# A chunk released, weighed and summed by halves, a node step's lump cut in two, and 528 edge columns summed beside 272 scattered

## The chip, the cores and the metric

The kernel runs on one core of a Trainium2 chip. The metric is the time of one execution on the device in microseconds (us); less is better. Values shown for a kernel are medians over its runs.

## What is computed

Four layers of a graph network run one after the other on 6250 nodes with 256 features and 100,000 edges, sorted by destination. Each layer ends in `x = layernorm(x + layer(x))`.

1. A graph attention layer with 8 heads: for each edge `exp(leaky_relu(s_src[src] + s_trg[dst]))` weighs the projected row of the source, and rows and weights are summed by destination.
2. Two SAGE convolutions: `mean of x[src] by dst @ W_l + b_l + x @ W_r`, each with a layer norm and relu.
3. A second attention layer, 8 heads of 64 features and then one of 256, summed by source: `segment_sum(exp(-leaky_relu(score)) * h[dst], src)`, with layer norm and elu.
4. A third attention layer with 4 heads of 64 and self loops.

So six times in the program a table row is gathered for each edge, possibly weighed, and summed by node.

## The kernel before

**Preparation.** For each of the two orders (by destination, by source) every edge gets a slot: a lane (partition) and a tile of 128 edges, so that a tile's edges all end in one block of 128 nodes. The edges stand as 800 columns of 125 each. For the order by destination a slot's content is brought to its place in two ways side by side. 512 columns (`SUMMED = CB * (LOOP_A + LOOP_B)`, 16 for each of 7 + 25 turns) are summed on TensorE: VectorE builds `tiles` (line 165), ScalarE `lanes`, TensorE multiplies them (line 560). During the last 25 turns VectorE also ranks the edges by source, two blocks of nodes in a turn (`rank_two`, one of its scans is line 682). The other 288 columns (`EC - SUMMED`) are scattered to memory by GpSimd, one indirect DMA for each (line 468). SyncE reads them back when all have landed, and VectorE combines both (`decode_slots`, from line 196). Then the first slots are loaded and the first edge phase starts.

**Edge phases.** A phase works on chunks of C = 4 tiles, 128 edges each. There are 208 chunks in the order by destination (phases 1, 2, 3, 6) and 220 by source (phases 4, 5). Phases 2 and 3 sum without weights (the two SAGE layers) and build the slots by source beside it (`HalfBuild`); phase 4 has rows of 520 floats, the others of 256 to 265. A group of G tiles ends in one block: G = 1 by destination (GC = 4 groups in a chunk), G = 2 by source (GC = 2). The engines each run the same list of chunks and meet by semaphores:

- GpSimd (`pool`) gathers the rows of chunk n with four indirect DMAs (line 999) into one of R buffers: R = 5 by destination, 4 in phase 4, 8 in phase 5. It first waits until the sums of chunk n - R have left the buffer (`summed`).
- VectorE adds TensorE's sums of chunk n - 2 to `acc` (line 1226), weighs the rows of chunk n (lines 1214, 1216), tells TensorE with `weighted`, builds `turned` for chunk n + 2 (line 1185), scores chunk n + 1 (from line 1198, where it waits for the rows), and in phases 2 to 4 builds the one-hot matrices (line 1168; ScalarE does it in the others, lines 1039 and 1042). In phase 4 ScalarE weighs one tile of the four (line 1019, `act_weighted`).
- TensorE (`pe`) takes, in its program's order, `sums(n - 1)` (line 1112) and then `own_scores(n + 2)` (line 1091), which waits for `turned`. Each group's last matmul increments `summed`. A sum waits for one of SUMS banks (3 to 6) that VectorE has emptied (`added`).

**Node steps.** From phase 2 on the nodes whose sums are complete are finished beside the gathers, a batch of 7 blocks in each turn of the chunk loop (30 or 32 chunks; 7 batches, of which the last runs after the phase's last chunk). A batch's work is cut by hand into slots, two for each chunk; `yield from at.to(33)` puts what follows into slot 33. `SageOut` is phase 3's: means and first products, normalisation, relu on ScalarE, then in slot 33 one addition of x1 and seven `bn_stats`, a second normalisation, a second product with 512 columns, and stores by SyncE.

## Time and profile before

| | us |
|---|---|
| median of 3 runs | 8205.78 (8199.59 to 8214.57) |
| the profiled execution | 8226.54 |
| its span, first to last instruction | 8224.1 |
| busy: TensorE | 6113.0 (74%) |
| busy: VectorE | 5986.3 (73%) |
| busy: GpSimd | 5447.9 (66%) |
| busy: ScalarE | 3890.6 (47%) |

The mean granted clock of TensorE is 0.829 of full speed. Busy shares are means over stages with different limits: of GpSimd's 5447.9 us, 5064.8 are the 5088 gathers, which all lie in the six edge phases. PE is TensorE, PEld its weight loads, DVE VectorE, ACT ScalarE, POOL GpSimd, SP SyncE; a q behind the name is the engine's queue that issues DMAs or waits.

### The profile page before, as it was taken

The numbers are of one execution on the slowest core, as the hardware profiler recorded it, in microseconds if no ns is written. First come the engines' busy times: TensorE is split into PE (matmuls) and PEld (weight loads), VectorE is DVE, ScalarE is ACT, GpSimd is POOL, SyncE is SP. The second block draws the span as 40 slices with busy tenths as digits, with TensorE's granted clock in tenths as the row PEclk, the third lists the DMA queues.
The fourth block names the chain that finished last, engine by engine and source line by source line (L and its number), as shares of the span: only waits on it lengthen the run. The fifth ranks groups of instructions, "written<-read, shape, count | busy, mean of one in ns | idle before, by whom it ended". The sixth has DMA issues, their size and how long they took to land. (4 is left out here: it accounts for less than half of the span.)

```text
span 8224.1 us, 145756 instructions
## 1 busy us (share of the span) xinstructions
PE 6113.0 (74%) x28965; PEld 3967.9 (48%) x28966; DVE 5986.3 (73%) x16638; ACT 3890.6 (47%) x10781; POOL 5447.9 (66%) x5385
## 2 busy tenths in 40 slices
PE   3685888884777876888885888888676776678886
PEld 2343555553555553555553344444455554455554
DVE  9996777766776775777775888788566665578887
ACT  1585444433665653555552444444344544344443
POOL 0576777770777775767772766677477776477775
PEclk6897777776999997999997989889777777677676
DMA  2002555562444444444454777678455557455555
GB/s 80 1 1 45 135 135 135 134 120 70 112 118 118 114 121 87 117 135 118 116 124 125 218 198 198 194 202 202 111 144 149 144 149 132 105 152 141 142 147 111
DMA packets 719731, 1048.56 MB, mean 127 GB/s; under 512 B 303180, under 2 KB 519756, under 8 KB 718924
## 3 DMA queue, kind: packets, MB, share of 16 engines
q0 software_dynamic: 281600, 792.78, 37.8%
q1 hardware_dynamic: 437324, 247.03, 11.8%
q8 instruction: 261, 4.28, 0.2%
q14 instruction: 546, 4.47, 0.2%
HBM read 969.66 MB, written 69.30 MB: 126 GB/s over the span
## 5 line engine op out<-in xcount | busy, mean ns | idle before, releaser
L999 POOL DMA_INDIRECT rows<-table,slots x5088 | 5064.8, 995 | 2250.2 <-issue 1483.6
L1112 PE MATMUL ps_sum<-rows,onehot 128*128 128x256 f32 (+3 forms) x10176 | 3669.2, 511 | 771.3 <-DVE acc L1226 309.5
L1112 PEld LDWEIGHTS ps_sum<-rows,onehot 128*128 128x128 f32 x10176 | 2216.6, 231 | 1702.7 <-issue 849.3
L1226 DVE TENSOR_TENSOR acc<-acc,ps_sum 128x256 f32 (+3 forms) x4208 | 1882.5, 447 | 929.6 <-PE ps_sum L1112 439.2
L1091 PE MATMUL ps_own<-sall,turned 128*128 x7776 | 579.1, 172 | 541.2 <-DVE turned L1185 534.5
L1091 PEld LDWEIGHTS ps_own<-sall,turned 128*128 128x128 bf16 x7776 | 473.9, 99 | 941.2 <-issue 839.6
L1039 ACT ACTIVATE apart<-iota_row,slots 128x128 f32<-128x128 f32 x2544 | 807.4, 388 | 7.6 <-issue 0.3
L1025 ACT ACTIVATE raw<-score 128x32 f32<-128x32 f32 (+1 forms) x440 | 96.6, 219 | 1336.0 <-DVE score L1203 1335.8
L285 PE MATMUL ps_part_half<-tiles_half,lanes_half 128*128 128x440 f16 x3200 | 700.4, 364 | 23.5 <-DVE tiles_half L165 21.7
L1216 DVE TENSOR_TENSOR rows<-rows 128x256 f32<-128x256 f32 x1664 | 697.2, 420 | 4.1 <-issue 3.4
L173 ACT ACTIVATE dist_half<-iota_row,neg_lane_by_src 128x128 f32<-128x128 f32 x1600 | 510.8, 390 | 399.9 <-PE ps_part_half L285 366.5
L177 ACT ACTIVATE lanes_half<-dist_half,code_by_src,neg_code_by_src 128x128 f32<-128x128 f32 x1600 | 659.0, 482 | 44.8
L1198 DVE TENSOR_TENSOR mine<-ps_own,rows 128x32 f32<-128x32 f32 (+2 forms) x856 | 149.4, 175 | 693.1 <-DMA rows<-table,slots 369.1
L165 DVE TENSOR_SCALAR tiles_half<-iota,tile_by_src 128x440 f16<-128x440 f16 x1600 | 508.9, 359 | 0.3
L285 PEld LDWEIGHTS ps_part_half<-tiles_half,lanes_half 128*128 128x128 f16 x3200 | 324.6, 102 | 326.2 <-issue 50.6
L1042 ACT ACTIVATE onehot<-apart,ones 128x512 f32<-128x512 f32 x636 | 459.1, 722 | 20.6
L1019 ACT ACTIVATE rows<-rows,raw 128x64 f32<-128x64 f32 x1760 | 443.4, 334 | 19.4 <-issue 15.1
L1168 DVE TENSOR_TENSOR onehot<-iota_row,slots 128x512 f32<-128x512 f32 x636 | 435.7, 685 | 21.6 <-PEq L942 13.3
L468 POOL DMA_INDIRECT scattered_by_dst<-acc x288 | 380.8, 1322 | 102.4 <-issue 102.4
L1216 DVE TENSOR_TENSOR rows<-rows,raw 128x512 f32<-128x512 f32 x660 | 435.7, 687 | 1.6 <-issue 1.3
L560 PE MATMUL sums_p<-tiles_p,lanes_p 128*128 128x416 f16 x2048 | 379.9, 341 | 60.3 <-DVE tiles_p L165 44.0
L1025 ACT ACTIVATE rows<-score,neg_bound 128x32 f32<-128x32 f32 x208 | 67.3, 324 | 602.7 <-DVE score_max L1207 602.7
(337 smaller groups left out, 5693.9 us busy)
## 6 DMA issues: line engine op xcount, KB each, us to landing
rows<-table,slots POOLq DMA_INDIRECT x5088
near<-nodes_by_src SPq DMA_DIRECT2D x440, 128.0 KB
near<-nodes_by_dst SPq DMA_DIRECT2D x416, 128.0 KB
acc<-table SPq DMA_DIRECT2D x147, 128.0 KB
slots<-slots_by_dst SPq DMA_DIRECT2D x832, 4.0 KB
table<-rows_sage_out SPq DMA_DIRECT2D x49, 260.0 KB
x<-acc SPq DMA_DIRECT2D x98, 128.0 KB
acc<-x SPq DMA_DIRECT2D x98, 128.0 KB
```

Source lines behind the costliest of these rows:

```text
L165: return dve.tensor_scalar(tiles, at_tile, edge.tile[:, bass.ds(col, 1)], None, ALU.is_equal)
L173: last = act.activation(dist[:, k, :], m.iota_row[:], ACT.Abs, bias=edge.neg_lane[:, bass.ds(col + k, 1)])
L177: last = act.activation(lanes[:, k, :], dist[:, k, :], ACT.Relu, bias=edge.code[:, bass.ds(col + k, 1)], scale=edge.neg_code[:, bass.ds(co ...
L285: last = pe.matmul(self.ps[part][:, 0:HALF[1]], part_of(self.lanes[:, u % 2, :, :], k, part), self.tiles[:, u % 2, k, :], start=False, sto ...
L999: pool.indirect_dma_start(rows[:, u % R, j, :], None, T, bass.IndirectOffsetOnAxis(ap=slots[:, u % S, j, 0:1], axis=0)).then_inc(m.gathere ...
L1019: last = act.activation(r, r, ACT.Copy, scale=raw[:, u % 2, j, h:h + 1])
L1039: last = act.activation(apart[:, j, :], m.iota_row[:], ACT.Abs, bias=nodes[:, u % S, j, 1:2], scale=-1.0)
L1042: act.activation(onehot[:, u % RO, :, :], apart[:], ACT.Relu, bias=m.ones[:, 0:1], scale=-1.0).then_inc(m.onehot_built, 1)
L1091: last = pe.matmul(ps_own[u % 2][:, j * 8:j * 8 + own], turned[:, u % 2, j * P:(j + 1) * P], own3[:, bass.ds(blocks[j // G], 1), k, :], st ...
L1112: last = pe.matmul(ps_sum[(GC * u + q) % SUMS][:, 0:summed_cols], onehot[:, u % RO, G * q + j, :], rows[:, u % R, G * q + j, 0:summed_cols ...
L1216: return dve.tensor_tensor(r, r, wide(w.rearrange("p (h w) -> p h w", w=1), [P, heads, hw]), ALU.mult)
L1226: dve.tensor_tensor(place, place, ps_sum[(GC * u + q) % SUMS][:, 0:summed_cols].rearrange("p (b w) -> p b w", b=1), ALU.add).then_inc(m.ad ...
```

## The change

The loop of columns gets a turn more (528 columns summed, 272 scattered). GpSimd waits for half of a chunk's sums before each pair of its gathers, with an increment of `pool_passed` ahead of each pair. VectorE increments `weighted` twice for a chunk, and TensorE waits for the first half ahead of its first group and for the second half, with ScalarE's tile, ahead of the group in the middle. In `SageOut` the addition of x1 and the moments are done in parts of four and three blocks over slots 33 to 35, and all later work of the batch lies two slots later.

```diff
@@ -34,7 +34,7 @@
 CG = 4
 CGROUPS = EC // CG
 CB = 16
-LOOP_A, LOOP_B = 7, 25
+LOOP_A, LOOP_B = 7, 26
 COUNTS = NB // LOOP_A
 SUMMED = CB * (LOOP_A + LOOP_B)
 EP = N_EDGES // EC
@@ -989,13 +989,13 @@
                 def body(i, count):
                     for u in range(count):
                         n = U * i + u
-                        if not below(n, R):
-
-                            pool.wait_ge(m.summed, g0 + GC * (n - R + 1))
-
                         pool.wait_ge(m.slots_in[u % S], in_slots(i, u))
-                        pool.sem_inc(m.pool_passed, 1)
                         for j in range(C):
+                            if j % 2 == 0:
+                                if not below(n, R):
+
+                                    pool.wait_ge(m.summed, g0 + GC * (n - R) + (j + 2) // G)
+                                pool.sem_inc(m.pool_passed, 1)
                             pool.indirect_dma_start(
                                 rows[:, u % R, j, :], None, T,
                                 bass.IndirectOffsetOnAxis(ap=slots[:, u % S, j, 0:1], axis=0)).then_inc(m.gathered[u % R], 16)
@@ -1095,16 +1095,19 @@
 
                 def sums(n, i, u):
                     if weights:
-                        pe.wait_ge(m.weighted, w0 + n + 1)
                         if act_onehot:
                             pe.wait_ge(m.onehot_built, c0 + n + 1)
-                        if act_tiles:
-                            pe.wait_ge(m.act_weighted, at["act_weighted"] + n + 1)
                     else:
                         pe.wait_ge(m.onehot_built, c0 + n + 1)
                         pe.wait_ge(m.gathered[u % R], in_rows(i, u))
                     for q in range(GC):
                         k = GC * n + q
+                        if weights and q == 0:
+                            pe.wait_ge(m.weighted, 2 * (w0 + n) + 1)
+                        if weights and q == GC // 2:
+                            pe.wait_ge(m.weighted, 2 * (w0 + n) + 2)
+                            if act_tiles:
+                                pe.wait_ge(m.act_weighted, at["act_weighted"] + n + 1)
                         if not below(k, SUMS):
 
                             pe.wait_ge(m.added, g0 + k - SUMS + 1)
@@ -1192,7 +1195,7 @@
                     dve.wait_ge(m.gathered[u % R], in_rows(i, u))
                     if mode == "neg" and not below(n, 2):
 
-                        dve.wait_ge(m.weighted, w0 + n - 1)
+                        dve.wait_ge(m.weighted, 2 * (w0 + n - 1))
                         if act_tiles:
                             dve.wait_ge(m.act_weighted, at["act_weighted"] + n - 1)
                     yield m.vec_step, step_of(dve.tensor_tensor(r, found[:, :, 0:heads], rows[:, u % R, :, feat:feat + heads], ALU.add))
@@ -1259,8 +1262,9 @@
                             dve.wait_ge(m.exped, w0 + n + 1)
                             for j in range(C - act_tiles):
                                 last = weigh(u, j)
+                                if j in (C // 2 - 1, C - act_tiles - 1):
+                                    last.then_inc(m.weighted, 1)
                                 next(adds, None)
-                            last.then_inc(m.weighted, 1)
                             rest_of(adds)
                             if not last_two:
                                 build_turned(n + 2, i, u + 2)
@@ -2168,8 +2172,9 @@
 
 
     name = "sage_out"
+    parts = ((0, 4), (4, SB))
     banks, products, stores, loads, uses_scores = 3, 2, 2, 2, True
-    vec, act_steps, hops, hops_back, for_pe, folds = 13, 0, 3, 3, 2, 2
+    vec, act_steps, hops, hops_back, for_pe, folds = 14, 0, 3, 3, 2, 2
 
     def make(self):
         Sage.make(self)
@@ -2222,7 +2227,7 @@
         self.may_load(sp, b)
         self.load_rows(sp, blks, st["h"], self.m.T[2], D)
         self.load_rows(sp, blks, st["x1"], self.m.T[1], D)
-        yield from at.to(42)
+        yield from at.to(44)
         self.store_rows(sp, blks, st["z"], self.m.x2, 0, b)
         yield from at.to(56)
         self.store_taken(sp, blks, st["rows"], self.m.T[3], 1, b, 1)
@@ -2230,7 +2235,7 @@
     def pe(self, b):
         pe, m, at, st, F = self.engine["pe"], self.m, Slots(), self.st, 2 * D
         yield from self.mean_products_pe(pe, b, at)
-        yield from at.to(38)
+        yield from at.to(40)
         pe.wait_ge(m.step_fold_taken, self.at["fold"] + 2)
         pe.wait_ge(m.step_pe, self.at["pe"] + self.for_pe * b + 2)
 
@@ -2238,7 +2243,7 @@
             self.chain(pe, st.ps_z, 16, st["xT"][:, k % 2, :], 2, self.w2, F)
             return self.chain(pe, st.ps_y, F, st["xT"][:, k % 2, :], 2, self.w2)
 
-        yield from self.turn_and_multiply(pe, at, 38, self.p(b, 1), halves(st["z"]), products)
+        yield from self.turn_and_multiply(pe, at, 40, self.p(b, 1), halves(st["z"]), products)
 
     def act(self, b):
         act, at, st = self.engine["act"], Slots(), self.st
@@ -2249,9 +2254,9 @@
         yield from at.to(32)
         a.take_over()
         a.hand_over(act.activation(st["z"][:], st["z"][:], ACT.Relu))
-        yield from at.to(35)
+        yield from at.to(37)
         root(act, st, a)
-        yield from self.copy_turned(act, at, 39, self.p(b, 1), 2)
+        yield from self.copy_turned(act, at, 41, self.p(b, 1), 2)
 
     def dve(self, b):
         dve, m, at, st, F = self.engine["dve"], self.m, Slots(), self.st, 2 * D
@@ -2265,16 +2270,23 @@
         yield from at.to(33)
         v.take_over()
         self.loaded(dve, b)
-        v.settled(dve.tensor_tensor(z[:], z[:], x1[:], ALU.add))
+        added = []
+        for n in range(len(self.parts) + 1):
+            yield from at.to(33 + n)
+            if n < len(self.parts):
+                lo, hi = self.parts[n]
+                added.append(v.tick(dve.tensor_tensor(z[:, lo:hi, :], z[:, lo:hi, :], x1[:, lo:hi, :], ALU.add)))
+            if n > 0:
+                v.tock(added[n - 1])
+                for k in range(*self.parts[n - 1]):
+                    last = dve.bn_stats(st["stats"][:, k, :], z[:, k, :])
+        v.settled(last)
         self.used(dve)
-        for k in range(SB):
-            last = dve.bn_stats(st["stats"][:, k, :], z[:, k, :])
-        v.settled(last)
-        yield from at.to(34)
+        yield from at.to(36)
         step_chain(dve, v, st)
-        yield from at.to(36)
+        yield from at.to(38)
         step_inverse(dve, v, st)
-        done = v.tick((yield from step_scale(dve, st, at, 36, z)))
+        done = v.tick((yield from step_scale(dve, st, at, 38, z)))
         v.tock(done)
         dve.memset(st["mark"][:, 0:1], 0.0).then_inc(m.step_pe, 1)
         self.made(dve.memset(st["mark"][:, 2:3], 0.0))
@@ -2282,7 +2294,7 @@
         blks = self.blocks(dve, "dve", b)
         sall = m.sall[m.scores_in ^ 1]
         for k in range(SB):
-            yield from at.to(41 + 2 * k)
+            yield from at.to(43 + 2 * k)
             if k == 0:
                 self.stored(dve, b, 1)
             dve.wait_ge(m.step_product, p + k + 1)
```

`Side.tick` lets an instruction increment the engine's own semaphore and returns the value; `tock` waits for it. `settled` is both at once.

## Rows read from the trace of the kernel before

**Rows 1.** Busy time by stretch: preparation's scatters, then the six edge phases.
```profile
265.00:747.00 482.00, 381.26 (x2057) 195.46 (x2057) 421.52 (x842) 362.74 (x1008) 380.24 (x288) 0.95 0.07 1
772.00:1834.00 1062.00, 854.53 (x4118) 604.14 (x4119) 753.59 (x2462) 461.57 (x1238) 807.85 (x832) 0.76 0.56 133
...
2052.00:3115.00 1063.00, 822.72 (x3751) 554.73 (x3750) 750.86 (x2094) 618.68 (x1655) 808.46 (x832) 0.95 0.43 116
3184.00:4325.00 1141.00, 946.30 (x4194) 613.95 (x4194) 829.86 (x2377) 632.38 (x1703) 826.33 (x832) 0.94 0.44 122
...
4437.00:5780.00 1343.00, 1105.06 (x4886) 552.18 (x4887) 1079.32 (x2184) 592.01 (x2096) 943.21 (x880) 0.90 0.74 202
5851.00:6990.00 1139.00, 783.67 (x4624) 596.21 (x4624) 689.81 (x2425) 543.35 (x1404) 853.08 (x880) 0.77 0.61 144
7066.00:8158.00 1092.00, 870.63 (x4114) 610.51 (x4114) 896.21 (x2981) 499.72 (x1285) 825.82 (x832) 0.72 0.57 144
```

**Rows 2.** Waits in phase 2 (2052:3115): us in total, times, longest us.
```profile
POOL rows L999 <- issue: 247.1, 811, 0.3
```

**Rows 3.** Waits in phase 4 (4437:5780).
```profile
POOL rows L999 <- PE ps_sum L1112: 146.4, 100, 11.2
...
DVE mine L1198 <- issue: 77.7, 54, 4.4
DVE mine L1198 <- DMA rows<-table,slots: 51.1, 43, 4.4
```

**Rows 4.** Waits in phase 3 (3184:4325).
```profile
POOL rows L999 <- PE ps_sum L1112: 70.5, 69, 3.6
```

**Rows 5.** Waits in phase 6 (7066:8158).
```profile
POOL rows L999 <- PE ps_sum L1112: 29.0, 60, 3.4
```

**Rows 6.** Timeline, end of the preparation: start, us, instruction, [idle before <- releaser].
```profile
672.39 1.88 DVE L682 TENSOR_TENSOR_SCAN count_p<-member_p,first_p,zero_p 128x800 f32<-128x800 bf16 x1
...
685.87 1.88 DVE L682 TENSOR_TENSOR_SCAN count_p<-member_p,first_p,zero_p 128x800 f32<-128x800 bf16 x1
...
708.34 0.17 PE L584 MATMUL sums_p<-iota,zero 128*128 128x1 f16 x1
...
746.04 1.19 POOL L468 DMA_INDIRECT scattered_by_dst<-acc  x1 [0.30 <-issue]
...
753.17 0.59 DVE L196 TENSOR_SCALAR acc<-sums_p 128x416 int32<-128x416 f32 x1 [45.65 <-DMA acc<-scattered_by_dst]
```

**Rows 7.** Groups by line, 400:700: busy us, mean ns, idle before.
```profile
L468 POOL DMA_INDIRECT scattered_by_dst<-acc x175 | 239.0, 1366 | 61.6 <-issue 61.6
```

**Rows 8.** Timeline of phase 4, around a turn of the batch loop (4813:4843).
```profile
4813.16 0.89 PE L1091 MATMUL ps_own<-sall,turned 128*128 x12 [2.85 <-DVE turned L1185]
...
4826.34 6.46 PE L1112 MATMUL ps_sum<-rows,onehot 128*128 128x512 f32 x8 [6.65 <-ACT rows L1019]
...
4832.94 3.68 PE L1112 MATMUL ps_sum<-rows,onehot 128*128 128x512 f32 x8
...
4833.64 1.42 POOL L999 DMA_INDIRECT rows<-table,slots  x1 [7.97 <-PE ps_sum L1112]
...
4842.77 0.19 DVE L1198 TENSOR_TENSOR mine<-ps_own,rows 128x32 f32<-128x32 f32 x1 [3.42 <-DMA rows<-table,slots]
```

**Rows 9.** Timeline of phase 4, POOL: first and last of 21 idle times over 2.14 us.
```profile
4468.71 1.42 POOL L999 DMA_INDIRECT rows<-table,slots  x1 [11.23 <-PE ps_sum L1112]
...
5755.15 0.94 POOL L999 DMA_INDIRECT rows<-table,slots  x1 [4.15 <-issue]
```

**Rows 10.** Timeline of phase 3, around slot 33 of one batch (3595:3621).
```profile
3595.24 2.01 DVE L2268 TENSOR_TENSOR acc<-acc 128x1792 f32<-128x1792 f32 x1
...
3596.27 1.81 POOL L999 DMA_INDIRECT rows<-table,slots  x1 [0.30 <-issue]
...
3600.47 1.22 PE L1112 MATMUL ps_sum<-rows,onehot 128*128 128x256 f32 x2 [4.90 <-DVE acc L1226]
...
3618.46 2.75 PE L1112 MATMUL ps_sum<-rows,onehot 128*128 128x256 f32 x8
```

## The prediction

> **What bounds the kernel now.** I read the stretches of the program first. There is a preparation, then six edge phases that gather table rows with GpSimd DMAs, and after each of them a short tail. In [rows 1] the columns are the stretch and its length, then each engine's busy time with its count of instructions, the granted clock, the DMA share and GB/s. The two numbers to compare are the length and POOL's count of DMAs. Phases 1, 2 and 5 take 1062, 1063 and 1139 us for 832, 832 and 880 gathers: 1.28, 1.28 and 1.29 us each. TensorE is 69 to 80% busy there and VectorE 61 to 71%. Phases 3, 4 and 6 take 1141, 1343 and 1092 us for 832, 880 and 832: 1.37, 1.53 and 1.31 us. So POOL's issue of gathers sets the pace, 5.1 us for a chunk of four, and phases 3, 4 and 6 lie 76, 217 and 27 us above what 1.28 us for each gather would give.
>
> Next I read whom POOL waits for. Before every gather it is idle for 0.30 us anyway [rows 2], so of each total I take off 0.30 us for each time. Phase 4: 146.4 - 100 x 0.30 = 116 us [rows 3]. Phase 3: 70.5 - 69 x 0.30 = 50 us [rows 4]. Phase 6: 29.0 - 60 x 0.30 = 11 us [rows 5]. These are the waits for TensorE's sums to free a rows buffer, and the change acts on them. Last I read the end of the preparation in order of time [rows 6], which is bound by something else.
>
> **The preparation: one more turn of columns, 16 scatters fewer.** The last of 288 scatters starts at 746.04 and takes 1.19 us after 0.30 idle, a pace of 1.49. VectorE then waits 45.65 us, until the scattered records have come back at 753.17. TensorE's column sums were over at 708.5. Sixteen scatters at 1.49 are 23.9 us. The extra turn lasts 685.87 - 672.39 = 13.48 us, and while the turns run a scatter costs (239.0 + 61.6) / 175 = 1.72 us [rows 7]: 8 scatters fall in it and cost 0.23 more each, 1.8 us. So the scatter side ends 22 us sooner. I take 23, since there are also some longer gaps in that tail. The column side moves from 708.5 to 722; decoding would start near 730, so the added turn (16 columns on three engines, and a ranking of two blocks that don't exist) lies in VectorE's present wait. Were that cover gone, its 13.5 us would count in full; 8 us of it are left. Bounds: 21 to 25 us saved.
>
> **Weights told by halves.** TensorE's own order is sums(n-1), own_scores(n+2), sums(n). own_scores(n+2) waits for `turned`, which VectorE builds after the last weigh of chunk n; the row at 4813.16 shows that wait, and the sum follows it [rows 8]. When TensorE comes to sums(n), VectorE's part of the weights is long there. The first-half wait opens nothing, in phases 1, 4, 5 and 6 alike, and costs VectorE an increment on an instruction that it runs anyway: 0. Only the wait for ScalarE's tile in phase 4 moves to the second half. At the turn of the batch loop TensorE stood 6.65 us for it (4826.34), and its sum then took 6.46 us where 3.68 is usual. If its own instructions are there by then, half of the sum fits into that wait. Between 0 and 3.3 us a turn, 6 turns; I count it within the term below.
>
> **Gathers released by halves.** The gathers of chunk n wait for the sums of chunk n-R. From now the first two wait for half of them. A stall shrinks by at most the time of half a sum, and the landing by at most two issues (2.5 us). It is a gain only where VectorE or TensorE would then have waited for the rows. In phase 4 (R = 4) this is so: the stall of 7.97 at 4833.64 is followed by VectorE's wait of 3.42 for rows at 4842.77 [rows 8], and over the phase VectorE waits 51.1 us for rows by name and 77.7 before the same instruction with no releaser shown, 129 us together [rows 3]. Half a sum is 3.68 / 2 = 1.84 us. 21 stalls are longer than that, from 4468.71 to 5755.15 [rows 9]: 21 x 1.84 = 39 us, and the shorter ones, cut to nothing, would bring it to 62. I take 50. Bounds: 0 (TensorE or VectorE is the bound behind every stall) and 116 (all the stall).
> In phase 3 (R = 5) a whole sum takes 2.75 us when it isn't held up [rows 10], half of it 1.4. POOL's lead counts where POOL takes the pace again: behind the node step and at the turn of the loop, 2 x 6 places: 17 us. Bounds 0 and 50. Phase 6: 8 of its 11 us. Phases 1, 2 and 5 have no such stalls: 0.
>
> **The halved lump.** In SAGE's second step VectorE adds x1 in one instruction of 2.01 us and takes seven moments at once. TensorE, with three banks, stood 4.90 us behind it [rows 10]. The moments are (4.90 - 2.01) / 7 = 0.41 each. The longest piece will be the add of three rows (0.86) and four moments (1.65): 2.5 us, so up to 2.4 of 4.90 are saved in each of the 6 batches that run beside gathers; the seventh runs when nothing is gathered. But VectorE is itself nearly full there, and its work stays. I take 2 x 6 = 12 us; bounds 0 and 15. The later steps move by two slots, one chunk; x2's store on SP goes from slot 42 to 44, still ahead of the store of rows at 56, and nothing in the phase waits for either. The release of the loads comes after the moments, far ahead of the next batch: 0.
>
> **POOL's own price.** Each chunk has one wait and one increment more, ahead of its third gather. The trace has no such pair in mid-chunk. The nearest row is phase 2's: 811 idle times before a gather, none over 0.3 us, 247.1 in all [rows 2]. The first gather of a chunk already has two waits and an increment ahead of it, and 247.1 - 811 x 0.30 = 3.8 us is all that 208 of them can have added: 0.02 us a chunk. Over 1272 chunks that is 0 to 25 us, 0 to 382 if each pair had a whole 0.30. I take 7, most of it in the phases paced by POOL.
> The Trainium skill would rather have a price here: "Advanced Engine Details and Errata", section Network/Comms, puts a sequencer's reading of a semaphore at 50 to 100 ns. As an estimate from that page, 1272 of them are 64 to 127 us, and the change would end between 46 us faster and 17 us slower. The row at hand speaks against it.
>
> **The sum.** 23 + 50 + 17 + 8 + 12 - 7 = 103 us. The profiled execution took 8226.54 us (its span is 8224.1, with 2.4 around it); 8123.5 would be its counterpart. It lies 20.8 above the median of the runs, 8205.78, so the median should be 8103. A difference of 0.2%, 16 us, is about what a measurement of this kernel can tell from no change.
>
> **The rivals.**
> *The ring was not the limit.* If, behind each stall, TensorE and VectorE set the pace, earlier rows only wait longer. For it: in phase 4 TensorE is 82% busy and VectorE 80%, in phase 3 83% and 73% [rows 1]. Against it: the 129 us in which VectorE waits for rows. Then only the preparation and a little more remain: -28, 8178 us. Chance 0.17.
> *The ring was nearly all of it.* Shorter loops feed themselves, stalls vanish in phases 3, 4 and 6 (50 + 116 + 11 = 177), with 23 and 12 besides, less 7: -205, 8001. What stays is the lengthening of POOL's own gathers: 1072 ns in phase 4 (943.21 / 880) against 971 (807.85 / 832) in phase 1 [rows 1]. A gather beside the 2.01 us add took 1.81 us [rows 10].
> The Trainium skill explains such a row: by "SBUF — State Buffer", section "SBUF: two separate sides", a VectorE instruction with two SBUF inputs can hold the port it shares with GpSimd for its whole length. By that rule this part doesn't shrink, as VectorE's work is the same; the trace agrees, with 1.81 against 0.95. Chance 0.12.
> *POOL pays in mid-chunk (slower).* Place: the wait and increment ahead of each third gather, in all six phases, as POOL is the pace-maker. The gains are 110 us without my 7, so it decides from 110 / 1272 = 0.086 us a chunk. With 0.12 it is 153 us: +43, 8249 us; with a full 0.30, +272. Against it stands [rows 2]. Chance 0.10.
> *No measurable change*, by a smaller price of this kind: 0.05, at 8206.
> My forecast: 0.56, own range 8050 to 8150.
>
> The range over the cases is 8010 to 8185 us. Faster by over 0.2%: 0.56 + 0.17 + 0.12 = 0.85, same 0.05, slower 0.10.
>
> **What the new profile would show.** Decoding starts near 730 instead of 753.17, VectorE's wait there falls from 45.65 to about 10, with 272 scatters. POOL's idle time before gathers in phase 2 stays 0.30 at most (else the slower rival). POOL's waits for sums shrink from 116 to near 60 us in phase 4 and from 50 to near 30 in phase 3, and the phases from 1343 to about 1293 and from 1141 to about 1112. Phases 1, 2 and 5 keep their lengths to 5 us. TensorE's 4.90 behind the add becomes about 2.5. I am wrong if phase 4's length stays although its stalls shrink (first rival), or if the gathers of phases 1 and 2 become dearer (third).

## The result and the profile after

The changed kernel takes 8133.73 us, median of 4 runs (8128.77 to 8148.43), where the kernel before took 8207.77 on the same chip: a ratio of 0.9912, 95% interval 0.9900 to 0.9925. That is 74 us less, where the prediction has 103 less, at 8103. The profiled execution took 8132.69 us and lies at its median; the one of before was some 20 us above its own, so the two traces differ by 94 us.

The stretches of the program in the changed kernel, as in [rows 1] (scatters of the preparation, then the six phases):
```profile
265.00:723.00 458.00, 394.10 (x2121) 201.80 (x2121) 434.54 (x869) 373.81 (x1040) 362.82 (x272) 0.98 0.07 1
749.00:1808.00 1059.00, 853.41 (x4120) 604.96 (x4120) 755.58 (x2462) 462.67 (x1242) 804.00 (x832) 0.77 0.57 134
2025.00:3088.00 1063.00, 822.44 (x3752) 556.41 (x3752) 749.84 (x2095) 618.24 (x1655) 808.06 (x832) 0.95 0.43 116
3153.00:4301.00 1148.00, 937.66 (x4176) 602.33 (x4176) 833.53 (x2376) 632.64 (x1702) 816.38 (x832) 0.94 0.44 121
4410.00:5692.00 1282.00, 1076.55 (x4884) 539.83 (x4885) 1069.31 (x2182) 591.39 (x2095) 957.34 (x880) 0.92 0.77 211
5763.00:6903.00 1140.00, 771.99 (x4624) 582.32 (x4624) 688.17 (x2424) 543.05 (x1403) 854.62 (x880) 0.78 0.61 143
6977.00:8066.00 1089.00, 862.73 (x4116) 609.23 (x4116) 891.89 (x2980) 498.87 (x1285) 830.10 (x832) 0.74 0.58 144
```
The reader is to compare lengths with [rows 1]. From the first gather to the end of the last, which is how phase lengths are given from here on, phase 4 went from 1341.2 to 1280.7 us, phase 6 from 1090.5 to 1087.3, phase 1 from 1061.0 to 1057.2; phases 2 and 5 kept theirs to 1.4 us. Phase 3 became *longer*, 1139.5 to 1146.5. Everything starts 23.5 us earlier (749.1 instead of 772.6), and the five tails between phases are 10 us shorter in all.

The end of the preparation, answering [rows 6]:
```profile
716.15 1.88 DVE L682 TENSOR_TENSOR_SCAN count_p<-member_p,first_p,zero_p 128x800 f32<-128x800 bf16 x1
...
722.41 1.19 POOL L468 DMA_INDIRECT scattered_by_dst<-acc  x1 [0.30 <-issue]
...
722.44 0.17 PE L584 MATMUL sums_p<-iota,zero 128*128 128x1 f16 x1
...
729.74 0.59 DVE L196 TENSOR_SCALAR acc<-sums_p 128x416 int32<-128x416 f32 x1 [8.11 <-DMA acc<-scattered_by_dst]
```
Decoding starts at 729.74. The last matmul of TensorE's columns and the last scatter now start within 0.03 us of one another (before, 708.34 and 746.04), and of VectorE's wait 8.11 us are left. The two sides are in balance.

The waits of the POOL queue in phase 2 (2025:3088), answering [rows 2]:
```profile
POOL rows L999 <- issue: 208.7, 685, 0.3
...
POOL rows L999 <- PE ps_sum L1115: 44.5, 146, 0.3
```
In phase 3 (3153:4301), answering [rows 4]:
```profile
POOL rows L999 <- PE ps_sum L1115: 126.5, 186, 4.7
```
In phase 4 (4410:5692), answering [rows 3]:
```profile
POOL rows L999 <- PE ps_sum L1115: 58.2, 83, 5.3
...
DVE mine L1201 <- DMA rows<-table,slots: 41.3, 38, 2.7
...
DVE mine L1201 <- issue: 22.7, 23, 3.0
```
In phase 6 (6977:8066), answering [rows 5]:
```profile
POOL rows L999 <- PE ps_sum L1115: 50.2, 152, 1.3
```
With the 0.30 of each gather taken off as before, phase 4's stalls fell from 116 to 58.2 - 83 x 0.30 = 33 us, and VectorE's waits for rows from 129 to 64. Phase 6: 11 to 5. Phase 3: 50 to 126.5 - 186 x 0.30 = 71 us, the wrong way. In phase 2 no idle time before a gather is over 0.3 us: the wait and increment in mid-chunk cost nothing that can be seen.

What lies behind phase 3 is in the timeline of one batch. Its lump, answering [rows 10], and what comes 15 us later:
```profile
3566.77 1.21 DVE L2278 TENSOR_TENSOR acc<-acc 128x1024 f32<-128x1024 f32 x1
...
3568.37 0.70 PE L1115 MATMUL ps_sum<-rows,onehot 128*128 128x256 f32 x2 [1.10 <-DVE acc L1229]
...
3569.17 0.94 DVE L2278 TENSOR_TENSOR acc<-acc 128x768 f32<-128x768 f32 x1
...
3574.96 0.70 PE L1115 MATMUL ps_sum<-rows,onehot 128*128 128x256 f32 x2 [1.82 <-DVE acc L1229]
...
3589.92 0.42 DVE L1229 TENSOR_TENSOR acc<-acc,ps_sum 128x256 f32 x1 [4.49 <-issue]
...
3590.40 1.22 PE L1115 MATMUL ps_sum<-rows,onehot 128*128 128x256 f32 x2 [6.15 <-DVE acc L1229]
...
3592.43 0.94 POOL L999 DMA_INDIRECT rows<-table,slots  x1 [4.75 <-PE ps_sum L1115]
```
and the place in the kernel before that the last three answer to:
```profile
3613.61 0.42 DVE L1226 TENSOR_TENSOR acc<-acc,ps_sum 128x256 f32 x1 [2.03 <-issue]
...
3614.09 1.22 PE L1112 MATMUL ps_sum<-rows,onehot 128*128 128x256 f32 x2 [3.73 <-DVE acc L1226]
...
3616.15 0.94 POOL L999 DMA_INDIRECT rows<-table,slots  x1 [3.24 <-PE ps_sum L1112]
```
The lump did what was forecast: TensorE's one wait of 4.90 is now in pieces of 1.82 at most. But VectorE stands idle for 4.49 us where it stood for 2.03, and "issue" says that no engine and no DMA held it up. The operations in that gap are not engine work but VectorE's own sequencer loading registers (minimum/median/maximum in ns, for the whole run):
```profile
L1892 DVEq TENSOR_LOAD <-order x42: 1044/1636/2337, 2174.9 to 8089.7; - x42
```
```profile
L1233 DVEq TENSOR_LOAD <-place_of x187: 1095/1350/3542, 2032.3 to 8083.0; - x187
```
The first is the step's load of the seven block numbers of its batch, right behind the scaling; the second is the chunk loop's load: twenty registers at the start of every fifth chunk in the order by destination (phases 2, 3 and 6), sixteen at every eighth in the order by source (phases 4 and 5). At 3585.36 and 3587.36 one follows the other. Before, the step's load stood alone, at 3611.51, and the loop's came 4.84 us later, at 3616.35. In the rows above the same two matmuls of `ps_sum` take 0.70 us after the short waits and 1.22 after the long ones; what follows the table of all kernels, at the end of the experiments, comes back to this.

### The profile page after: what moved, and what is told of

Read it like the earlier page. It is cut to its first block and busy times, and to the rows that moved or that the text cites. A ratio compares the mean times of both kernels' runs of the same rounds, so it can differ in the third digit from the quotient of the medians.

```text
span 8130.9 us, 149671 instructions
## 1 busy us (share of the span) xinstructions
PE 6053.9 (74%) x29029; PEld 3929.6 (48%) x29030; DVE 5991.9 (74%) x16669; ACT 3902.1 (48%) x10813; POOL 5436.5 (67%) x5369
## 5 line engine op out<-in xcount | busy, mean ns | idle before, releaser
L1115 PE MATMUL ps_sum<-rows,onehot 128*128 128x256 f32 (+3 forms) x10176 | 3594.7, 502 | 787.0 <-DVE acc L1229 306.2
L1115 PEld LDWEIGHTS ps_sum<-rows,onehot 128*128 128x128 f32 x10176 | 2173.4, 227 | 1694.7 <-issue 875.5
L1019 ACT ACTIVATE rows<-rows,raw 128x64 f32<-128x64 f32 x1760 | 443.4, 335 | 17.3 <-issue 12.9
L468 POOL DMA_INDIRECT scattered_by_dst<-acc x272 | 363.4, 1336 | 95.5 <-issue 95.5
L1188 DVE TENSOR_SCALAR turned<-near,part_col 128x512 bf16<-128x512 bf16 x856 | 318.9, 373 | 53.4 <-DMA near<-nodes_by_src 51.4
```

What stands on the lines that cost most here:

```text
L1019: last = act.activation(r, r, ACT.Copy, scale=raw[:, u % 2, j, h:h + 1])
L1115: last = pe.matmul(ps_sum[(GC * u + q) % SUMS][:, 0:summed_cols], onehot[:, u % RO, G * q + j, :], rows[:, u % R, G * q + j, 0:summed_cols ...
```

## The experiments

Theory A, formed on the trace after, says that phase 3 isn't paced by POOL's ring. TensorE is behind all the time and waits only for VectorE's sums, so what counts there is every pause of VectorE; the moved steps brought two register loads together, and that took back more than the halved lump gave. The rivals are named with each run. Twelve kernels were run. Phase lengths come from each one's own trace, that is from one execution, which need not lie at the median of its kernel (in the run with the gathers alone it was the shortest of four, in the one without the weights by halves the longest of five). How far such a length can be trusted is seen where two kernels have the same code for a phase: in phase 3 they agree within 3.4 us, in phase 4 they differ by up to 26.

**Gathers by halves alone**
```
 for j in range(C):
     if j % 2 == 0:
         if not below(n, R):
             pool.wait_ge(m.summed, g0 + GC * (n - R) + (j + 2) // G)
         pool.sem_inc(m.pool_passed, 1)
```


> The kernel before with the gathers released by halves alone. Theory (the ring of rows buffers is the limit in phase 4): phase 4's gathers fall from 1341 us to 1285 or less and POOL's waits for sums there from 116 to near 35 us; phase 3 gains too, some 5 to 15 us of 1139; phases 1, 2 and 5 keep their lengths to 4 us, so the median is 60 to 75 us under the kernel before. Rival (the phase gained by the tile of ScalarE being waited for later): phase 4 stays above 1320 and the whole moves by under 25 us.


Ratio 0.9957 (0.9940 to 0.9974), 8179.92 against 8219.95: 40 us. Phase 4 1297.1 (-44), phase 6 1081.4 (-9), phases 1, 2 and 5 within 4 us, phase 3 1140.2 (+0.7). The ring was a limit in phase 4 and none in phase 3. The theory had more than that: 60 to 75 us in all, 1285 or less in phase 4, and 5 to 15 in phase 3.

**Weights by halves alone**
```
 if weights and q == 0:
     pe.wait_ge(m.weighted, 2 * (w0 + n) + 1)
 if weights and q == GC // 2:
     pe.wait_ge(m.weighted, 2 * (w0 + n) + 2)
     if act_tiles:
         pe.wait_ge(m.act_weighted, at["act_weighted"] + n + 1)
```


> The kernel before with the weights told by halves alone, and ScalarE's tile waited for in mid-chunk. Theory (TensorE comes to the sums after the last weigh in any case): all phases within 4 us of before but phase 4, which gains 0 to 15 us; the median within 0.2% of before. Rival (the early start of the sums is worth much): phase 4 gains 30 us or more.


Ratio 0.9991 (0.9981 to 1.0001): nothing that can be measured.

**The split lump and the moved steps alone**
```
-        v.settled(dve.tensor_tensor(z[:], z[:], x1[:], ALU.add))
+        for n in range(len(self.parts) + 1):
+            yield from at.to(33 + n)
...
-        yield from at.to(34)
+        yield from at.to(36)
         step_chain(dve, v, st)
```


> The kernel before with the change of the second SAGE step alone: addition and moments in parts, all later steps two slots later. Theory A (the two slots bring the batch's load of 7 block registers on VectorE right ahead of the chunk loop's load of 20, and the two together stop the additions): VectorE's pause there is 4.5 us and not 2.0, TensorE's wait behind the add shrinks from 4.9 to about 2, and phase 3 is as long as before or up to 10 us longer (1139 to 1150). Theory B (my prediction: only the lump counts): phase 3 is 8 to 15 us shorter, 1124 to 1131.


Ratio 0.9995 (0.9985 to 1.0005), and phase 3 at 1146.3, 7 us longer than before, with pauses of 4.5 us. This part alone makes phase 3 slower.

**The change, with the step's registers loaded later** (at the first take of a product, slot 43)
```
-        blks = self.blocks(dve, "dve", b)
         for k in range(SB):
             yield from at.to(43 + 2 * k)
             if k == 0:
+                blks = self.blocks(dve, "dve", b)
```


> The changed kernel with one line moved: VectorE loads the batch's 7 block registers at slot 43, where they are first used, and not right after the scaling. Theory A: the pause of 4.5 us at that place in each of 6 batches falls to 2 or less, phase 3 goes from 1146 to 1128 to 1136 us, and the whole is 10 to 18 us faster than the changed kernel (8134), 8116 to 8124. Theory C (phase 3 is longer for another reason, such as the stalls of POOL in mid-chunk): phase 3 stays at 1143 to 1149.


Ratio 0.9919 (0.9902 to 0.9936). The pause fell from 4.5 to 2.6 us and phase 3 from 1146.5 to 1137.9: right in kind, but the whole can't be told from the change. The forecast of 10 to 18 us under the change isn't borne out by the ratios. The other load and the scaling still stand together.

**The shift alone** (lump whole, all that follows it two slots later)
```
-        yield from at.to(34)
+        yield from at.to(36)
         step_chain(dve, v, st)
-        yield from at.to(36)
+        yield from at.to(38)
         step_inverse(dve, v, st)
```


> The kernel before with one part of the change alone: the second step's later parts come two slots later, its lump of one add and six statistics stays whole. Theory A (two register loads side by side): TensorE's wait of 4.7 at the lump stays, the wait of 3.7 two chunks on becomes about 6.3, a turn of phase 3 goes from 169.5 to about 172, and phase 3 from 1139.5 to about 1155 us. Rival (it is the split of the lump that cost, the shift nothing): phase 3 stays within 3 us of 1139.5.


Phase 3 1158.8 us, +19. It is a single execution, but its rows name the place:
```profile
3616.66 0.42 DVE L1226 TENSOR_TENSOR acc<-acc,ps_sum 128x256 f32 x1 [4.46 <-issue]
...
3617.14 1.22 PE L1112 MATMUL ps_sum<-rows,onehot 128*128 128x256 f32 x2 [6.16 <-DVE acc L1226]
```
The shift costs 19 us; with the split beside it (the third kernel above) it was 7. So the split is worth 12 here, and the step that was priced at nothing ate it.

**Half of TensorE's products in phase 3 left out** (each chain over half of its contraction)
```
+    def chain(self, pe, ps, cols, xT, n, w, start=0):
+        return Sage.chain(self, pe, ps, cols, xT, n // 2, w, start)
```


> The kernel before, with half of the products of both steps of phase 3 left out (every chain of matmuls runs over the first half of its contraction, 2 of 4 and 1 of 2); nothing else differs. Theory A (TensorE is the limit of phase 3; the POOL waits are only where its lag comes out): some 20 us of TensorE's work leave a turn, so that it catches up with the gathers between two pauses; a turn goes from 169.5 to between 152 and 160 us, phase 3 from 1139.5 to between 1060 and 1095, and the waits of the POOL queue from 50 us to under 20. Rival (VectorE's pauses and the ring set the phase, TensorE's product work is hidden): phase 3 stays above 1125 and the waits above 40.


Phase 3 1071.1 us, -68, in a single execution. The waits of one turn of the batch loop, first in the kernel before (3494:3664), then here (3493:3648), where a turn is 15 us shorter:
```profile
PE ps_sum L1112 <- DVE acc L1226: 26.5, 14, 5.8
```
```profile
PE ps_sum L1112 <- DVE acc L1226: 12.5, 9, 3.7
PE ps_sum L1112 <- DMA rows<-table,slots: 8.4, 8, 1.7
```
Before, TensorE waits in a whole turn for nothing but VectorE's sums, never for rows: the gathers are always ahead. With less work it waits for rows eight times. In the same kernel the stalls of the POOL queue are gone (60 times 0.3 us):
```profile
POOL rows L999 <- PE ps_sum L1112: 18.3, 60, 0.3
```

**The same, with gathers by halves**


> The kernel of the run just before (half of both steps' products of phase 3 left out) with the gathers released by halves of a chunk. Theory A: now that TensorE catches up, the half chunk is worth something: phase 3 is 2 to 12 us shorter than without it, where with all products it was 0. Rival (the ring could give nothing in this phase for another reason, such as the lump being longer than the ring is deep): again within 1 us.


Phase 3 1070.6, against 1071.1, again in a single execution. My theory had 2 to 12 us here and was wrong: with TensorE caught up, no stall was left for the half chunk to shorten. In this phase the ring is worth nothing from either side; between the same two kernels phase 4 fell from 1328.1 to 1280.1.

**The change, with one slot of shift instead of two**
```
-        yield from at.to(36)
         step_chain(dve, v, st)
-        yield from at.to(38)
+        yield from at.to(37)
         step_inverse(dve, v, st)
...
-            yield from at.to(43 + 2 * k)
+            yield from at.to(42 + 2 * k)
```


> The changed kernel, with the second step's later parts put back by one slot where the change has two: the second piece's statistics and the chain of seven stand in one slot, and all that follows comes one slot (half a chunk) later than before. VectorE's load of seven registers then no longer stands beside the chunk loop's load of twenty. Theory A (TensorE is behind for the whole of phase 3 and waits only for VectorE's sums, 26.5 us in a turn of 169.5; the halved lump takes its wait there from 4.7 to 1.1 + 2.6, and the load that came beside another gave back more): the pause of 4.5 us is back at about 2, the wait of TensorE that read 6.3 is back at about 3.7, a turn reads about 168.5 where the change reads 171.0, and phase 3 about 1133 us (1146.5 with the change, 1139.5 before); the whole about 13 us under the change, some 0.9900 of the kernel before. Rival B (it is moving the steps at all that costs, by what they then stand beside at the turn of the loop): phase 3 stays at 1142 or more and the whole at 0.9915.


Ratio 1.0025 (1.0016 to 1.0035), slower than the kernel before: all of the change's gain is gone. Phase 3 is 1214.4 us, which neither theory had. The pauses did shrink to 2.1, as expected, but a chunk has two slots and an odd shift puts TensorE's products and VectorE's takes into the other half of it. VectorE's waits for products in phase 3, first with the change, then here:
```profile
DVE sall L2301 <- PE step_y_sage_out L1984: 56.6, 40, 1.6
```
```profile
DVE sall L2300 <- PE step_y_sage_out L1984: 156.2, 39, 6.5
```
From 1.4 to 4.0 us each: VectorE asks for the product before TensorE's queue has come to it. That the chunk's sums then wait behind it, and that the half chunk is the reason, is read from these waits and from the schedule; no further run tried it.

**The change, with nothing moved** (the second piece's moments and the chain in slot 35; root, inverse, scaling, products, takes and store where they were before)
```
-        yield from at.to(36)
         step_chain(dve, v, st)
-        yield from at.to(38)
+        yield from at.to(36)
         step_inverse(dve, v, st)
...
-            yield from at.to(43 + 2 * k)
+            yield from at.to(41 + 2 * k)
```


> The changed kernel, with the second step's lump in two pieces as in the change, but nothing after it moved: the statistics of the second piece and the chain of seven stand one slot later than the chain did before, and the root, the inverse, the scaling, the products, the takes and the store stand where they stood before the change. Theory A (TensorE is the limit of phase 3; the split saves it about 1 us of waiting in a turn, and what the change gave back came from the two slots by which the rest was moved, 2.6 us in a turn): TensorE's wait of 4.7 at the lump becomes 1.1 and about 3.5, the wait of 3.7 two chunks on is back, a turn reads 168.5 to 169.5, phase 3 1130 to 1140 us (1146.5 with the change), and the whole is about 10 us under the change, 0.9900 of the kernel before. Rival (steps crowded into a slot put ScalarE or the root late, and TensorE's products wait for them): phase 3 above 1146 and the whole above 0.9915.


8131.59 us, ratio 0.9894 (0.9877 to 0.9911); phase 3 1122.7 us, 24 less than with the change and 7 under the lower end of what was expected. The two loads are 4.8 us apart again:
```profile
3584.52 0.42 DVE L1229 TENSOR_TENSOR acc<-acc,ps_sum 128x256 f32 x1 [2.04 <-issue]
...
3589.84 0.42 DVE L1229 TENSOR_TENSOR acc<-acc,ps_sum 128x256 f32 x1 [1.77 <-issue]
...
3590.31 0.70 PE L1115 MATMUL ps_sum<-rows,onehot 128*128 128x256 f32 x2 [1.61 <-DVE acc L1229]
```

**Nothing moved, and the registers loaded at the first take**
```
-        blks = self.blocks(dve, "dve", b)
...
         for k in range(SB):
             yield from at.to(41 + 2 * k)
             if k == 0:
+                blks = self.blocks(dve, "dve", b)
```


> The kernel of the run just before, with VectorE's load of the batch's seven registers moved from right behind the scaling to the first take of a product. Theory A (a pause of VectorE behind the scaling is a wait of TensorE, and where phase 3 is TensorE's, each one taken away is gained whole): TensorE's wait of 3.7 becomes about 2, a turn is 1.5 us shorter than without it, phase 3 1122 to 1132 us, and the whole 10 us under the run just before, about 0.9890 of the kernel before. Rival (the load costs the same wherever it stands): no difference of over 3 us between the two.


8119.89 us, ratio 0.9887 (0.9868 to 0.9905), the fastest kernel here. Phase 3 is 1114.0, 9 us under the run just before; the intervals of the two totals overlap, and that with the change's does a little too (0.9900 to 0.9925).

**The change without the weights by halves**


> The changed kernel with one of its parts taken out: the weights are told to TensorE by whole chunks again, and ScalarE's tile is waited for ahead of the chunk's first sum. Theory A, as the prediction has it: the weights told by halves save 0 to 3 us in a turn of phase 4 and nothing elsewhere, so that this runs within 0 to 20 us above the changed kernel, most likely 8: some 0.9915 to 0.9930 of the kernel before, with phase 4 between 1281 and 1297 us. Rival (the two parts that tell by halves work only together): phase 4 at 1300 or more and the whole at 0.9935 or above.


8149.48 us, ratio 0.9914 (0.9899 to 0.9929), against 0.9912 with them. In phase 4 the wait for ScalarE's tile is back, 29.2 us (19.9 in the kernel before) where the change has none by that name, and the phase reads 1305.7. That is what the rival wanted of phase 4 (1300 or more), but its other half, a whole at 0.9935 or above, didn't come:
```profile
PE ps_sum L1112 <- ACT rows L1019: 29.2, 8, 7.8
```

**The fastest kernel without the weights by halves**


> The fastest kernel so far (the change, with nothing moved behind the lump and the seven registers loaded at the first take), without the weights told by halves: only the preparation, the gathers by halves, the split lump and the later load are left. Theory A (the weights told by halves are worth next to nothing; phase 3 is set by VectorE's pauses): phase 3 again 1110 to 1118 us, phase 4 between 1285 and 1310, the whole 0.9880 to 0.9905 of the kernel before, with the interval below 0.9915, the value measured for the change. Rival (the weights by halves carry 10 to 20 us of phase 4 and the gain of the two runs before hangs on them): 0.9910 or more.


8120.98 us, ratio 0.9890 (0.9874 to 0.9907); phase 3 1117.4, phase 4 1303.4. In phase 4 the five kernels with gathers and weights by halves have a mean of about 1290, the four with the gathers alone by halves about 1297, and each group spreads over 20 us or more. So the weights by halves are worth nothing that these runs can tell. With the weights alone by halves the wait for ScalarE's tile is gone too, but TensorE's wait for `turned` reads 188.9 us where it was 183.3, and its idle time before a sum with no releaser 30.9 where it was 17.3.

One account covers most of phase 3. TensorE's busy time and its waits for VectorE's sums, in the whole phase, for the kernels that have all its products:

| kernel | granted clock | busy, us | waits for sums, us | their sum, against before | phase 3, against before |
|---|---|---|---|---|---|
| before | 0.94 | 946.3 | 148.5 | | 1139.5 |
| gathers by halves | 0.94 | 944.8 | 150.0 | 0.0 | +0.7 |
| weights by halves | 0.94 | 946.5 | 149.3 | +1.0 | +0.7 |
| lump and moved steps | 0.94 | 937.0 | 160.5 | +2.7 | +6.8 |
| shift alone | 0.93 | 944.4 | 168.0 | +17.6 | +19.3 |
| change | 0.94 | 937.7 | 163.6 | +6.5 | +7.0 |
| change, load later | 0.95 | 934.3 | 154.5 | -6.0 | -1.6 |
| change, one slot | 0.94 | 969.0 | 189.6 | +63.8 | +74.8 |
| change without weights | 0.94 | 936.2 | 161.2 | +2.6 | +5.7 |
| nothing moved | 0.95 | 929.9 | 144.6 | -20.3 | -16.8 |
| and load later | 0.96 | 924.4 | 142.7 | -27.7 | -25.5 |
| and without weights | 0.96 | 930.8 | 140.1 | -23.9 | -22.1 |

The phase follows this sum to 5 us, with one slot of shift to 11, and POOL's stalls don't enter it. The rows of waits behind it, for before and for the kernel with nothing moved:
```profile
PE ps_sum L1112 <- DVE acc L1226: 148.5, 83, 6.3
```
```profile
PE ps_sum L1115 <- DVE acc L1229: 144.6, 89, 6.8
```
Where nothing is moved, the waits fell by 4 us only, and the busy time by 16. So the pauses seem to cost more than the waiting: behind the longer ones TensorE also runs at a lower clock. Stretches at the end of TensorE's waits of 4.90 (which ends at 3600.47) and 3.73 (3614.09) in the kernel before, in the columns of [rows 1]:
```profile
3600.00:3607.00 7.00, 6.53 (x18) 4.12 (x19) 5.26 (x20) 2.29 (x8) 5.02 (x6) 0.53 0.38 102
3613.00:3620.00 7.00, 5.91 (x16) 3.63 (x17) 3.60 (x10) 1.22 (x5) 2.94 (x4) 0.53 0.20 58
```
Behind the wait of 6.15 in the change, which ends at 3590.40:
```profile
3586.00:3596.00 10.00, 5.60 (x15) 3.37 (x16) 3.34 (x9) 0.63 (x3) 3.26 (x4) 0.50 0.23 64
```
And with nothing moved, behind the wait of 2.67 that ends at 3577.06, and from the one of 2.98 (3585.00) to past that of 1.61 (3590.31):
```profile
3577.00:3581.00 4.00, 3.94 (x13) 2.23 (x14) 3.96 (x14) 2.67 (x9) 3.08 (x4) 0.61 0.41 112
3581.00:3590.00 9.00, 4.72 (x23) 2.95 (x21) 4.92 (x17) 5.15 (x16) 5.01 (x6) 1.00 0.28 82
3590.00:3600.00 10.00, 9.69 (x44) 6.01 (x45) 7.10 (x21) 4.04 (x12) 6.09 (x7) 1.00 0.36 91
```
A clock of 0.50 is TensorE's lower level, 1.2 GHz, and 1.00 its upper, 2.4. Over the whole phase the trace has TensorE at the lower level for 136 us before and in the change, for 103 with nothing moved, and for 87 with the load later too. As an estimate, work that takes half as long at the upper level gains half of the 33 us between the first and the second of these, 17 us, about what the busy time lost. No run holds the clock fixed, so the two shares aren't separated by an experiment, and a few records of matmuls are missing in each trace (4194 in the phase before, 4176 in the change and about as many with nothing moved), which alone can move a busy time by several us.

## Why the prediction was right, and where it wasn't

**Preparation, -23.** Right: -23.5 in the starts, decoding at 729.74 for "near 730", a wait of 8.11 left for "8 us of it". No other edit moves these starts (773.0 in the kernel with the gathers alone).

**Phase 4's ring, -50 (bounds 0 and 116).** Right in mechanism, and the first rival falls for this phase: the gathers alone shorten phase 4 by 44 us. The two profiled executions differ by 60.5, but before's was a long one. In four kernels whose phase 4 has gathers by whole chunks and weights as before (before, the lump alone, the shift alone, half the products) it is 1321.5 to 1341.2, mean 1331.5; in the nine that have gathers by halves 1280.1 to 1305.7, mean 1292.7. So the term was about 39 for the 50 forecast, or 35 by the four among the nine whose weights are as before. That 39 is also what the prediction got from its 21 long stalls alone is luck as far as these lengths can tell. The second rival falls too: 33 us of stalls stay.

**Phase 3's ring, -17.** This is one of the two steps that failed. It took every stall of POOL as time that POOL could win. With gathers alone the phase didn't change. POOL's stalls there are the shadow of TensorE's lag. The prediction named that as its first rival, and for this phase alone it holds; the sign was to be had before, since in the turn at 3494:3664 TensorE waits for no rows at all.

**The halved lump, -12, and the moved steps, "0".** The split is worth 12 with the shift (19 - 7) and about 17 where nothing moves. The first is the figure of the prediction, the second lies above its bound of 15: it counted 2 us less of waiting in each batch and nothing for the clock, whereas in the table that gain is 4 of waiting and 16 of busy time. The sentence that failed is "nothing in the phase waits for either: 0". It looked at SP's stores and the release of loads, and forgot what else the step issues on VectorE itself: a load of seven registers, moved from the middle of a stretch to just ahead of the loop's load of twenty. Price: 19 us by the run with the shift alone. Together with the ring, phase 3 came out at +7 for -29: 36 us, more than the whole miss of 29 (74 for 103).

**Phase 6, -8.** -3 between the two profiles, -9 with the gathers alone, and -7 between the means of the kernels without and with the gathers by halves (1089 and 1082).

**Weights told by halves, 0 to 3.3 a turn.** At the low end, as nothing is seen in the totals.

**POOL's own price, +7.** Zero: no idle time over 0.3 us before a gather in phase 2, and phases 1, 2 and 5 at most 1.4 us longer than before. The slower rival needed 0.086 us a chunk and falls: whatever a wait and an increment take stands within the 0.30 us between gathers. By the Trainium skill's "Advanced Engine Details and Errata", section Network/Comms, which puts a sequencer's reading of a semaphore at 50 to 100 ns, 1272 readings would add an estimated 64 to 127 us; nothing of it is seen in these lengths.

**The sum.** -103 was made of terms that measure about -23.5, -39, +7 and -3 to -9; with the tails, 10 us shorter, of which the prediction said nothing, that comes near the -74 of the medians. One size stays open. The change and the run with its load later have phase 4 at 1280.7 and 1284.1, the kernels with nothing moved at 1300.7 and 1295.6. The granted clock of TensorE was 0.92 and 0.93 in the first two, 0.92 and 0.91 in the latter. It may be no more than the spread between executions: the run with the gathers alone and the one with half the products and the gathers have the same code in phase 4 and read 1297.1 and 1280.1.

## What to carry to other kernels

A stall of the gathering queue is worth removing only in a phase where the consumer, between two pauses, comes to wait for rows again. Look through one turn of the loop for such a wait before pricing the stall. And when steps are moved along a hand-made schedule, list every instruction that moves, register loads included, with what stands beside each at the new place: here a shift by one chunk cost 19 us, one by half a chunk cost the whole gain, and the same split with nothing moved gained 17. Read TensorE's granted clock behind each pause as well: a pause behind which it falls costs more than its own length.

## What the runs showed of the hardware

A load of registers on VectorE is no engine work and isn't counted as busy, but it stops the engine: 1.64 us for seven registers, at the median, with 2.03 us of idle VectorE around it, and about 4.5 us of idle VectorE for a load of seven and one of twenty in a row. The time doesn't go by the number of registers alone: the chunk loop's load takes 1.35 us for twenty and 1.10 for sixteen (medians of phases 3 and 4), both less than the step's load of seven. The Trainium skill's "Runtime: NRT & Kernel Launch", section "The ~15µs preamble/postamble breakdown", gives about 1.3 us for the register loads from HBM that the runtime puts around a kernel; the 1.35 here, for a load from a table in SBUF, lies close to it. The Trainium skill's "Runtime: NRT & Kernel Launch", section "Instruction fetch mechanics", has about 200 ns for each register, in bulk too, which is an estimated 4 us for twenty. For this load from SBUF the measurement decides, 1.35.

TensorE's granted clock fell from 0.98 or 1.00 to its lower level, 0.50, or near it in the mean of a stretch, behind waits of 4.90, 3.73 and 6.15 us (0.53, 0.53 and 0.50 in the stretches that follow) and behind one of 2.67 (0.61), and stayed at 1.00 behind others of 2.98 and 1.61. Two matmuls of 256 columns took 0.70 us at the upper level and 1.22 behind the long waits.

A wait and an increment between two indirect DMAs on GpSimd, 1272 of them, cost nothing that could be measured.
